# The second attention unrolled, its scores in row tiles from compact keys, both kinds turned, attended and normalised together

## The edit

The hardware loop is gone: every step is unrolled, and waits are on constants. The tasks of a unit are spread over more steps: its keys are turned two steps ahead, its queries one ahead, and after the maxima's step the queries are turned again in the next, scores come two steps behind it and attending three (before: turned again and scored in the next step, attended two steps behind). Windowed and global kind are turned together (four transposes into one bank and one copy; the queries keep two copies), attended into one bank, and normalised in one pass. The scores' weights are now the compact keys, 32 rows of them for each head, in place of the padded keys with 128 rows; the score tile is one buffer of four banks in place of two of two. In the diff the removed lines of the engines' step loops are left out, since the listing above has them. The padded keys stay for the maxima, in a ring of three in place of four. A few small tasks of VectorE and GpSimd (norms, residual adds) change their places in the step, and two small copies of GpSimd are gone.

```diff
--- before.py
+++ after.py
...
     FIRST, LAST = -4 * NG, UNITS + 2 * NG
-    LOOP = (1, B // 2 - 2)
-    KEEP = 4
+    KEYS, QUERIES, SCORED, ATTENDED = 2, 1, 2, 3
+    K_RING, PAD_RING, V_RING = KEYS + SCORED + 1, 3, 6
     W = S // 4
     SCALE = float(HD) ** -0.5
     WINDOWED, GLOBAL = 0, 1
-    A_ORDER = ("Mg", "Kw", "Mw", "Qg", "yT", "xT", "Kg", "Qw")
-    D_ORDER = ("m0", "wq", "q", "v", "m1", "wk", "m2", "k", "m3", "Og", "mw", "Ow", "op")
-    def steps(eng):
-        for k in range(FIRST, LOOP[0] * ROUND):
-            yield Step(k)
-        with eng.Fori(*LOOP) as i:
-            for j in range(ROUND):
-                yield Step(LOOP[0] * ROUND + j, i, LOOP[0])
-        for k in range(LOOP[1] * ROUND, LAST):
-            yield Step(k)
+    A_ORDER = ("xT", "K", "M", "Q", "yT")
+    D_ORDER = ("wq", "m0", "m1", "m2", "m3", "mw", "O", "q", "v", "wk", "op", "k")
...
+        return {"xT": r == 1 and batch(b + 2), "K": unit(k + KEYS), "M": unit(k - 1), "Q": unit(k + QUERIES),
+                "yT": r == 3 and batch(b - 1)}[task]
...
+        return {"wq": r == 2 and batch(b + 2), "wk": r == 2 and batch(b + 2), "q": r == 3 and batch(b + 2),
+                "k": r == 3 and batch(b + 2), "v": r == 0 and batch(b + 1), "O": unit(k - ATTENDED),
+                "op": r == 0 and batch(b - 2)}[task]
...
-        ks = sb("ks", [P, 2, 2, S], F32R)
-        kpad = sb("kpad", [P, KEEP, 2, G, S], F32R)
+        kc = sb("kc", [P, K_RING, 2, S], F32R)
+        kpad = sb("kpad", [P, PAD_RING, 2, G, S], F32R)
         qs = sb("qs", [P, 2, S], F32R)
         qw = sb("qw", [P, 2, TPB, 3, W], F32R)
-        qsm = sb("qsm", [P, 2, S], F32R)
-        v32 = sb("v32", [P, KEEP, TPB, G, SLOT])
+        qsm = sb("qsm", [P, 2, 2, S], F32R)
+        v32 = sb("v32", [P, V_RING, TPB, G, SLOT])
         pg = sb("pg", [P, 2, G, TPB, S])
         pw = sb("pw", [P, 2, G, TPB, P])
-        otg, otw = sb("otg", [P, S]), sb("otw", [P, S])
-        ps_s = ctx.enter_context(nc.psum_tensor("a1_ps_s", [P, 2, 1024], F32))
-        ps_o, ps_a = pb("ps_o")[:, 0:S], pb("ps_a")[:, 0:S]
-        ps_d = [pb(f"ps_d{n}") for n in range(2)]
+        ot = sb("ot", [P, 2 * S])
+        ps_s = pb("ps_s", [P, G, TPB * S])
+        ps_o, ps_a = pb("ps_o", [P, 512]), pb("ps_a", [P, 512])
...
+            def stack(src, u):
+                t0 = (u % NG) * G
+                for kind in (WINDOWED, GLOBAL):
                     for t in range(TPB):
-                        last = nc.tensor.matmul(ps_s[:, n % 2, jj * 512 + t * S:jj * 512 + (t + 1) * S],
-                                                kpad[:, u % KEEP, GLOBAL, 2 * c + jj, t * P:(t + 1) * P],
-                                                qsm[:, GLOBAL, :], start=True, stop=True)
+                        n = kind * S + t * P
+                        last = nc.tensor.transpose(ps_a[:, n:n + P], stacked(
+                            src[:, (u // NG) % 2, kind, t * H + t0:t * H + t0 + G, :]), ident[:, :])
+                last.then_inc(a_full, 1)
+            def scores(k, kind, n):
+                u = k - SCORED
+                for t in range(TPB):
+                    queries = slice(0, S) if kind == GLOBAL else slice(t * P, (t + 1) * P)
+                    for j in range(G):
+                        rows = slice(SLOT * j, SLOT * (j + 1))
+                        last = nc.tensor.matmul(ps_s[:, j, t * n:(t + 1) * n],
+                                                kc[rows, u % K_RING, kind, t * P:(t + 1) * P],
+                                                qsm[rows, (k - 1) % 2, kind, queries], start=True, stop=True)
                 last.then_inc(scores_full, 1)
...
+            for k in range(FIRST, LAST):
                 b, r = k // NG, k % NG
+                if d_live(k, "wq"):
+                    pe.wait_ge(a_done, a_count(k - 1, "xT"))
+                    project(k, "wq")
+                if unit(k - SCORED):
+                    pe.wait_ge(a_done, a_count(k - 1, "M"))
+                    wait(pe, exp_done, exps_of(k - 1, 3))
+                    scores(k, GLOBAL, S)
+                if a_live(k, "xT"):
+                    wait_a(k, "xT")
+                    pe.wait_ge(z_mixed, b + 3)
+                    transposes(lambda t: rows_of(Z, b + 2)[:, t * D:(t + 1) * D])
                 if unit(k):
+                    pe.wait_ge(kpad_loaded[k % PAD_RING], 128 * (k // PAD_RING + 1))
+                    pe.wait_ge(a_done, a_count(k - 1, "Q"))
+                maxima(k, 0)
+                if unit(k - ATTENDED):
+                    u = k - ATTENDED
+                    pe.wait_ge(exp_done, exps_of(k - 1, 3))
+                    pe.wait_ge(v_ready, u + 1)
+                    wait(pe, o_copied, attends(k - 1))
                     for t in range(TPB):
                         for j in range(G):
+                            nc.tensor.matmul(ps_o[SLOT * j:SLOT * (j + 1), 0:S], v32[:, u % V_RING, t, j, :],
+                                             pg[:, u % 2, j, t, :], start=t == 0, stop=t == TPB - 1)
                     for t in range(TPB):
                         for j in range(G):
+                            last = nc.tensor.matmul(ps_o[SLOT * j:SLOT * (j + 1), S + t * P:S + (t + 1) * P],
+                                                    v32[:, u % V_RING, t, j, :], pw[:, u % 2, j, t, :],
                                                     start=True, stop=True)
+                    last.then_inc(o_full, 1)
+                maxima(k, 1)
+                if a_live(k, "K"):
+                    if k + KEYS == 0:
+                        pe.wait_ge(consts, 1)
+                    pe.wait_ge(stacks_ready, 2 * ((k + KEYS) // NG + 1))
+                    wait_a(k, "K")
+                    stack(kt, k + KEYS)
+                maxima(k, 2)
+                if unit(k - SCORED):
+                    pe.wait_ge(exp_done, exps_of(k, 2))
+                    scores(k, WINDOWED, P)
+                maxima(k, 3)
+                if a_live(k, "M"):
+                    pe.wait_ge(d_done, d_count(k - 1, "mw"))
+                    wait_a(k, "M")
+                    stack(qt, k - 1)
+                window_maxima(k)
+                if d_live(k, "O"):
+                    wait_d(k, "O")
+                    pe.wait_ge(o_copied, attends(k))
+                    for n in range(0, 2 * S, P):
+                        last = nc.tensor.transpose(bank(k, "O")[:, n:n + P], ot[:, n:n + P], ident[:, :])
+                    last.then_inc(d_full, 1)
+                if a_live(k, "Q"):
+                    pe.wait_ge(stacks_ready, 2 * ((k + QUERIES) // NG + 1))
+                    wait_a(k, "Q")
+                    stack(qt, k + QUERIES)
...
+            for k in range(FIRST, LAST):
                 b, r = k // NG, k % NG
+                if unit(k - SCORED):
+                    global_exp(k, 0)
+                if a_live(k, "xT"):
+                    act.wait_ge(a_full, a_count(k, "xT"))
+                    nc.scalar.copy(xT[:, :], ps_a[:, 0:S]).then_inc(a_done, 1)
+                if unit(k - SCORED):
+                    global_exp(k, 1)
+                if unit(k - ATTENDED):
+                    act.wait_ge(o_full, attends(k))
+                    nc.scalar.copy(ot[:, :], ps_o[:, :]).then_inc(o_copied, 1)
+                if a_live(k, "K"):
+                    act.wait_ge(a_full, a_count(k, "K"))
+                    nc.scalar.copy(kc[:, (k + KEYS) % K_RING, :, :].rearrange("p a s -> p (a s)"), ps_a[:, :]
+                                   ).then_inc(a_done, 1)
+                if a_live(k, "M"):
+                    act.wait_ge(a_full, a_count(k, "M"))
+                    nc.scalar.copy(qsm[:, k % 2, :, :].rearrange("p a s -> p (a s)"), ps_a[:, :]).then_inc(a_done, 1)
+                if unit(k - SCORED):
+                    u = k - SCORED
+                    act.wait_ge(scores_full, 2 * u + 2)
+                    nc.scalar.activation(pw[:, u % 2, :, :, :].rearrange("p a b c -> p a (b c)"), ps_s[:, :, 0:S],
+                                         ACT.Exp).then_inc(exp_done, 1)
+                if a_live(k, "Q"):
+                    act.wait_ge(a_full, a_count(k, "Q"))
+                    nc.scalar.copy(qw[:, (k + QUERIES) % 2, :, 0:3:2, :],
+                                   ps_a[:, 0:S].rearrange("p (t w s) -> p t w s", t=TPB, w=2))
+                    nc.scalar.copy(qs[:, (k + QUERIES) % 2, :], ps_a[:, S:2 * S]).then_inc(a_done, 1)
...
+                if d_live(k, "O"):
+                    dve.wait_ge(d_full, d_count(k, "O"))
+                    heads = bank(k, "O")[:, :].rearrange("p (n s) -> p n s", s=SLOT)
+                    n = 2 * TPB * G
+                    nc.vector.reciprocal(ro[:, :], heads[:, :, HD]).then_inc(recip, 1)
+                    dve.wait_ge(recip, attends(k))
+                    nc.vector.tensor_tensor(both[:].rearrange("p a n d -> p (a n) d"), heads[:, :, 0:HD],
+                                            ro[:, :].unsqueeze(2).to_broadcast([P, n, HD]),
```

(185 more changed lines are left out.)

386 lines of the change are left out of this document (115 added, 271 removed).

## The computation

```python
v = x @ w_v + b_v
wq, wk = jnp.split(x @ w_wqk + b_wqk, 2, axis=-1)        # 16 heads of 8, windows of 64
wdots = jnp.einsum('bhnid,bhnjd->bhnij', wq, wk) * SCALE + w_bias
wout = jnp.einsum('bhnij,bhnjd->bhnid', softmax(wdots), wv)
q, k = jnp.split(x @ w_qk + b_qk, 2, axis=-1)
dots = jnp.einsum('bhid,bhjd->bhij', q, k) + g_bias
out = jnp.einsum('bhij,bhjd->bhid', softmax(dots), vg)
return (wout + out) @ w_out + b_out
```

## Where the time went without the edit

| | |
|---|---|
| median of 3 runs | 1673.67 us (1670.59 to 1674.14) |
| the profiled execution's own time | 1673.4 us |
| its span in the profile | 1671.6 us |
| TensorE busy, whole span | 1406.6 us (84%) |
| VectorE busy | 1152.4 us (69%) |
| ScalarE busy | 988.6 us (59%) |
| GpSimd busy | 785.7 us (47%) |
| mean granted TensorE clock | 0.952 |

### One profiled run, no edit

The page is one execution under the profiler, slowest core; times in us unless marked ns, Lnnn a source line. Parts: engine busy times, 40 slices in busy tenths (PEclk is TensorE's granted clock), DMA queues, the critical chain, the costliest instruction groups (busy, mean ns, idle before and its releaser), DMA issues. The chain is left out here.

```text
span 1671.6 us, 37275 instructions
## 1 busy us (share of the span) xinstructions
PE 1406.6 (84%) x12185; PEld 1070.2 (64%) x12185; DVE 1152.4 (69%) x3192; ACT 988.6 (59%) x1685; POOL 785.7 (47%) x1008
## 2 busy tenths in 40 slices
PE   2699999999985879993388888988889999689997
PEld 1456666666543658892366666666666766478886
DVE  3378888888764669996466666667667666557666
ACT  0488888888863557772056666655656666333432
POOL 7875666787533529996644333334433210101111
PEclk9899999999996899997599999999999999799999
DMA  5000000111111202222111111111111110000000
GB/s 201 16 21 21 23 21 22 30 30 30 34 30 34 62 13 67 73 71 81 35 43 36 36 36 32 36 32 39 36 33 30 30 30 23 1 1 7 13 13 20
DMA packets 75075, 60.31 MB, mean 36 GB/s; under 512 B 17088, under 2 KB 71104, under 8 KB 74560
## 3 DMA queue, kind: packets, MB, share of 16 engines
q1 hardware_dynamic: 70848, 50.21, 10.5%
q0 software_dynamic: 4096, 8.40, 1.7%
HBM read 20.01 MB, written 13.37 MB: 20 GB/s over the span
## 5 line engine op out<-in xcount | busy, mean ns | idle before, releaser
L539 ACT ACTIVATE a_p<-a_ps_s 128x1024 f32<-128x1024 f32 x256 | 258.3, 1031 | 25.0 <-PE a_ps_s L398 22.0
L1284 DVE TENSOR_REDUCE a_qt<-a_ps_d 128x2 fp32r<-128x512 f32 x256 | 176.0, 687 | 111.2 <-PE a_ps_d L1065 109.6
L645 DVE TENSOR_REDUCE a_qt<-a_ps_d 128x2 fp32r<-128x512 f32 x256 | 174.5, 687 | 47.6 <-PE a_ps_d L409 43.1
L807 POOL TENSOR_TENSOR a_rn<-a_ss,a_half 128x16 f32<-128x16 f32 x64 | 185.9, 2922 | 1.5
L1201 ACT ACTIVATE a_pg<-a_ps_s 128x1024 f32<-128x1024 f32 x128 | 131.7, 1030 | 12.6 <-PE a_ps_s L1042 7.5
L1033 PE MATMUL a_ps_a<-ident,a_qt 128*128 128x128 f32 x512 | 104.2, 285 | 35.3 <-ACT a_qw L1195 23.8
L1065 PE MATMUL a_ps_d<-a_kpad,a_qs 128*128 128x512 f32 x256 | 126.1, 493 | 7.9 <-DVE a_qt L1284 6.8
L416 PE MATMUL a_ps_o<-a_p,a_v 128*32 128x256 f32 x2048 | 129.4, 393 | 3.7 <-ACT a_p L539 3.7
L409 PE MATMUL a_ps_d<-a_kpad,a_qs 128*128 128x512 f32 x256 | 126.9, 496 | 4.1 <-DVE a_qt L645 1.8
L1525 POOL COPY a_v<-a_vt 128x64 f32<-128x64 f32 x64 | 15.4, 240 | 216.1 <-PE a_ps_o L1151 216.1
L1195 ACT CAST a_ks<-a_ps_a 128x256 fp32r<-128x256 f32 x128 | 47.7, 372 | 112.1 <-PE a_ps_a L1033 96.2
(11 more groups left out here) (362 smaller groups left out, 4163.6 us busy)
## 6 DMA issues: line engine op xcount, KB each, us to landing
a_kpad<-a_ks SPq DMA_DIRECT2D x512, 32.0 KB, 1.8
a_kpad<-a_kq SPq DMA_DIRECT2D x256, 32.0 KB, 1.8
f_xin<-xs SPq DMA_DIRECT2D x39, 128.0 KB, 2.2
ys<-f_yout SPq DMA_DIRECT2D x39, 128.0 KB, 2.1
w<-in_w SPq DMA_DIRECT2D x2, 2304.0 KB, 11.4
out_x<-X SPq DMA_DIRECT2D x8, 256.0 KB, 2.3
xs<-f_zero SPq DMA_DIRECT2D x15, 128.0 KB
wgu<-in_wgu SPq DMA_DIRECT2D x1, 1152.0 KB
```

The lines of the kernel that those rows point to most:

```text
L539: nc.scalar.activation(probs[:, u % 2, 2 * c:2 * c + 2, :, :].rearrange("p a b c -> p (a b c)"), ps_s[:, 2 * c:2 * c + 2, :].rearrange("p ...
L645: nc.vector.tensor_reduce(qt2[:, (k - PEAK) % 4, 2 * part:2 * part + 2, SHIFT], bank(k, f"m{part}")[:, :].rearrange("p (a b) -> p a b", b= ...
L807: nc.gpsimd.tensor_tensor(rn[:, part * c:(part + 1) * c], ss[:, part * c:(part + 1) * c], half[:, 0:c], ALU.pow).then_inc(rn_ready, 1)
L1284: nc.vector.tensor_reduce(qt[:, b % 2, GLOBAL, n:n + 2, SHIFT], bank(k, f"m{part}")[:, :].rearrange("p (j s) -> p j s", s=S), AX.X, ALU.ma ...
```

## Expected

The prediction took TensorE, and the waits between it and the engines behind it, to bound the second attention. 64 units falling from 9.41 to 7.3 us save 135 us, giving 1540 us, between 1508 and 1588.

## Timing with the edit

The kernel now needs 5.5% less time.

The changed kernel takes 1581.82 us (median of 8 runs, 1577.49 to 1587.43) against 1674.27 us for the one before, a ratio of 0.9449 with a 95% interval of 0.9431 to 0.9466: 92 us or 5.5% faster. Forecast were 1540 us, between 1508 and 1588: the measured time is inside the range, 6 us from its slow end.

The account below looks back on a forecast made before the run.

Parts of the forecast that it names:

- The scores in row tiles: Second attention's scores: eight global matmuls fall from 1.36 to 0.51 us, the windowed half priced at 0.51 at most.
- All of it on the path: Second attention: the 1.42 us a unit that TensorE loses in the scores shortens the unit in full.
- (8.37 - 1.42): Second attention: TensorE's busy time a unit, 8.37 us before, less 1.42 us for the scores.
- A unit of 7.3 us: Second attention: the unit falls from 9.41 to 7.3 us, 7.2 if as close as the first attention, plus VectorE's bursts.
- the first attention's 97%: Unrolled first attention keeps TensorE busy 97.16 of 100 us; dividing by 0.97 gives the second attention's unit of 7.2 us.
- VectorE's bursts: Second attention: VectorE's work for the norms comes in bursts, so the unit is put at 7.3 us, not 7.2.
- The single score buffer: Second attention: one kind must leave before the other enters; unit 9.41 becomes 9.6 us, kernel 1686; slower at chance 0.04.

## Looking back

### Why the prediction was right in direction and 42 us too low

**What sped the kernel up.** The main cause is that TensorE, which bounds the second attention, has less to do and no longer waits for ScalarE. In four undisturbed steps near the stage's end it was busy 32.58 of 36.20 us before, with 3.5 us of waiting for ScalarE's copies, and 27.72 of 28.00 us after. The parts don't stand alone. With the scores and the attending one step closer again the same four steps took 34.7 us, and the kernel 1713 us; with the two kinds turned apart 34.1 us and 1681 us; with the scores from 128-row weights alone put back 30.7 us and 1619 us. Undone one by one they cost 6.7, 6.1 and 2.7 us, together 15.5, where the whole change brought 8.2: each of the first two, if missing, leaves TensorE waiting again at nearly the old pace. They are not shares of one sum. In the first two runs the order within the step had to change as well. The hardware loop shows no cost: in the kernel before without its gathers (the indirect transfers on GpSimd that fetch the experts' outputs) four unrolled steps took 36.8 us and four steps of the loop 36.6 to 36.9. Attending into one bank and normalising in one pass were not undone alone, so their share stays open.

**The scores in row tiles: 0.51 us for the global ones.** The prediction priced eight matmuls with 32 rows at 0.51 us, from the first attention. That is right in size: the eight global ones took 0.51 us, the windowed ones 0.44. The Trainium skill, "TensorEngine Tiling (Array Packing)", section "Key Properties", says that different tiles of the array can load weights and multiply in parallel. The trace agrees: 0.95 us for both kinds in row tiles against 2.44 with weights of 128 rows.

**"All of it on the path": wrong.** The prediction took the 1.42 us a unit that the scores' own matmuls lose as time that TensorE, and so the unit, loses. With the wide weights alone put back the scores were busy 1.25 us longer, but TensorE as a whole, and with it the unit, only 0.68 us, 37 us for the kernel; the rest overlaps with its other rows. That the forecast of TensorE's busy time still came out, (8.37 - 1.42) = 6.95 us a unit against 27.72 / 4 = 6.93, is luck: the turns, for which the prediction took nothing from TensorE, about made up for it. With the two kinds turned apart (and another order within the step) TensorE was busy 2.65 us longer in four steps, 0.66 a unit. Its busy share was 99% with either kind of weights, which doesn't tell the two kernels apart. The Trainium skill, "Trainium Kernel Development and Optimization", section "Performance Expectations", calls matmul busy time a bad metric for how close a kernel is to roofline, because matmuls are pipelined; here the trace agrees, with 99% at 7.0 us a unit and 99% at 7.68.

**A unit of 7.3 us, from the pace of the first attention, which keeps TensorE 97% busy: near for undisturbed steps, wrong for the stage.** The prediction got its 135 us as 64 units that fall from 9.41 to 7.3 us. Undisturbed the unit is 7.0 us. Over 200 us in mid-stage it is 8.08. The step that failed is this one: it took the first attention's 97% for a stage that has, in 12 of its 16 sequences, four gathers in a row on GpSimd. The average of the unit before held their cost without showing it, as the old order had idle time in which most of a hold disappeared.

**What the runs showed in its place.** With the gathers left out the changed kernel took 1513 us, and the kernel before 1645 us. The change was then worth 131 us, close to the 135 forecast, though in part by errors that cancel, as said above; with them it was worth 92. They cost the stage itself 10.6 us before and 47.8 us after. Of the 47.8 us, 27.0 are TensorE standing idle: in each run of four gathers ScalarE and VectorE start some 2.5 us late (a hold), and TensorE runs out of work. The other 20.7 us TensorE is busy longer over the same matmuls, and there the clock is the difference: its mean over the stage was 0.95 in place of 1.00. Behind one hold it was granted at 0.50, 1.2 GHz, for over 3 us (1130 to 1133 us in the trace), and four turns took 1.09 us, where they took 0.63 at the same place behind a hold after which the clock stayed at 1.00. The Trainium skill, "TensorE: Matmul & The Clock Gate", section "Part 1: The HAM clock gate (the "warmup" mystery)", names an idle TensorE as what brings its clock to 1.2 GHz. The trace agrees: without gathers, and with one gather to a step (1553 us), the 400 us from 860 us on are granted 1.00 throughout; with four in a row stretches of 40 us in mid-stage have 0.87 to 1.00.

**VectorE's bursts.** The prediction added 0.1 us a unit, from 7.2 to 7.3, for norms of VectorE that come in bursts. No run isolates them; without gathers VectorE was busy 89% and TensorE 99.45 of 100 us, at 7.05 us a unit, so all waits of TensorE together cost some 0.04 us a unit.

**The single score buffer.** The prediction's strongest way to a slower kernel was that one kind's scores must leave this buffer before the other's enter. It did not bite in the order chosen. It did where the scores were put a step closer, in another order within the step: TensorE then waited 0.94 us for the exponentials before the windowed scores, in a kernel of 1713 us. So the danger was real, and the order with one more step between avoids it.

### What to carry to other kernels

Price a new order by the waits it hides together, and undo its parts one by one before calling any of them the cause; here two of the three parts that were undone alone each took back the whole gain or more. Before trusting an average unit, look for what comes once in several steps: a hold of 2.5 us that costs little in a slack stage costs its length and the slower TensorE clock behind it in a full one. Where gathers are prepared on GpSimd in a row next to a busy TensorE, spread them over steps: one to a step gave 28 us here, a ratio of 0.9267 against 0.9449.

### What the hardware showed unexpectedly

- While GpSimd prepared four gathers in a row, ScalarE and VectorE started 2.7 and 2.3 us after TensorE's rows that they waited for had ended, within 40 ns of each other. With one gather to a step a hold above 1 us came once in the stage, and without gathers never. Which signal is held, and by what, stays open; a plain transfer of the same bytes was not tried.
- Behind ten of the eleven holds of the changed kernel the granted clock fell to 0.50 for over 3 us, when TensorE was busy again. TensorE had been idle for 1.98 to 3.58 us in one piece in them, and for 1.96 us in the eleventh, after which the clock stayed at 1.00. With the scores from 128-row weights put back the clock also fell behind holds in which TensorE's longest idle piece was 1.1 to 1.3 us; in the kernel before, with pieces of 1.0 to 1.1 us, it stayed at 1.00. So the length of the one idle piece doesn't tell by itself whether the clock falls.
